# Rows of ones by GpSimd, the first context by the sync queue, and a new order of work in a five-block attention kernel

## The chip, the cores and the metric

The kernel runs on the 8 cores of one Trainium2 chip. Each core computes two of the 16 batches, with the same program and no traffic between cores. The metric is the device time in microseconds of the slowest core. Three runs of the kernel before gave 699.74, 700.59 and 696.85 (median 699.74); a fourth execution was profiled.

## The reference, cut to what matters

```python
x = L0(src=ctx, tgt=x)       # norm(x + self attention), norm(+ cross attention to ctx), norm(+ feed forward)
x = L1(x, ctx)               # norm, causal self attention; norm, cross attention; norm, feed forward
x = L2(x, ctx, mask)         # norm(x + cross attention), scores*m - (1-m)*1e10 before the softmax
x = L3(x, ctx, ctx)          # phi = elu: KV = phi(ctx)^T ctx, attn = phi(x) KV / (phi(x) . sum phi(ctx)), norm(x + attn)

def attention(q_in, kv_in):  # 16 heads of 8; x is (16, 256, 128), ctx is (16, 1601, 128)
    scores = einsum('bhqd,bhkd->bhqk', Q, K) / sqrt(8)
    return einsum('bhqk,bhkd->bhqd', softmax(scores), V) @ wo
```

## The kernel before, in words

There are five blocks of attention for each of a core's two batches: self (0), cross (1), causal self (2), cross (3), masked cross (4). A `Job(p, b)` is block p of batch b. Behind the last block comes the linear attention of L3. The keys of a self attention are 256, of a cross attention 1601.

All of a job's work goes by quads of four heads. The names below are those of the tasks in the code.

- **Queries and keys.** `qproj` and `kproj` project (TensorE), ScalarE adds the bias and writes a float32 copy and a bfloat16 copy; `qsplit` (VectorE) and `ksplit` (VectorE for self, GpSimd for cross, in four chunks of some 400 keys) cut the float32 value into three bfloat16 parts by subtracting and casting (`split_keys`, lines 966 to 971). `qr` and `kr` lay the parts of a quad out as rows by matmuls with `pick_q` and `pick_k` (line 1126). For a cross job the rows of keys are made by DMA instead: three `kstore` (line 937, GpSimd's queue) write the parts to DRAM, and `kspread` (line 1644, GpSimd's queue, two transfers) reads them back into `kx`, tile rows 3 to 50 of each half of 64. Rows 0 to 2 of each half of `kx` hold ones.
- **The ones.** For self keys they come with `kr`. For cross keys VectorE writes a constant into the first rows of `hid` (line 1407), and the task `clear` copies them by DMA from the sync engine into rows 0 to 2 of both halves of both batches' `kx` (line 1032). TensorE waits for it (`keys_set`) before a batch's first cross maxima, and ScalarE before it first uses `hid`.
- **Maxima.** `mx` and `mxt` (line 1167) multiply queries by keys into PSUM; VectorE takes the maximum of each row (lines 1460, 1454, for self 1463), `nm` joins a quad's maxima and GpSimd splits them (lines 1685 to 1692); `mt` (line 1195) sends them to the query rows (`qx` rows 0 to 2, so that the ones take the maximum off each score).
- **Probabilities.** `st` (line 1086) makes scores by keys, ScalarE takes the exponential (line 1283), `pv` (line 1104) multiplies by values, `qc` copies a quad's sums out. A cross quad has 13 such exponentials, a self quad 2.
- **The rest of a block** (`finish_tasks`): `tsu0`, `tsu1` (transposes of the sums, line 1202), `tat`, `op`, norms (`ln`: VectorE's statistics, then GpSimd's power, `nl`: VectorE's scaling at lines 1549 to 1554), `tX`, `f0`, `f1`, `ff`, and `tT` (line 1223), which gives the next job its input.
- **Linear attention**: `load_ctxn` loads the context, then three passes over it make `phi`: `phik1` (GpSimd, a minimum), `phik2` (ScalarE, line 1392, the exponential), `phik3` (VectorE, line 1564); `kv` (line 1243, TensorE, 26 matmuls) multiplies phi by the context, and `la` (line 1249) applies it. There is one `ctx_n` and one `phi`, so batch 1's loading waits for batch 0's `kv`.

The order of work on each engine is written when the program is built. `make_plan` plays all tasks against durations (`stages`), conditions (`after=`), PSUM banks, and a rank (`urgency`, smaller goes first); on each engine it takes the lowest rank among the tasks that could begin within `NEARLY`. What it gives (`ORDER`) is what each engine then runs, strictly in line. Conditions given with `after=` alone hold in the plan; on the chip only the waits in the engines' own code hold. So a number of `URGENCY` moves instructions everywhere.

At the start the sync engine requests x of batch 0, `w_first`, two rows of biases, x of batch 1, then four `clear` transfers, then `w_soon`, rows and x again; ScalarE's queue requests `w_next` and the first context (lines 1285, 1286).

## Time and profile before

| | us |
|---|---|
| median of three runs (lowest, highest) | 699.74 (696.85, 700.59) |
| the profiled execution, its own time | 694.78 |
| span of its slowest core, core 6, from the first to the last instruction | 692.8 |
| busy on core 6: TensorE matmuls, VectorE, ScalarE, GpSimd | 594.6, 532.2, 477.5, 165.4 |
| mean granted clock of TensorE on core 6 | 0.945 |

Times in the trace count from the span's start. Work of one engine is in line: an instruction that waits holds up all behind it. In the timeline, "[3.10 <-issue]" is idle time of the engine ahead of the row and what ended it; "SPq", "ACTq" and "POOLq" are the sequencers that issue DMAs. The granted clock is a share of full speed; 1.00 is 2.4 GHz and 0.50 is 1.2 GHz.

### The profile page before, as it was taken

The numbers are of one execution on the slowest core, as the hardware profiler recorded it, in microseconds if no ns is written. First come the engines' busy times: TensorE is split into PE (matmuls) and PEld (weight loads), VectorE is DVE, ScalarE is ACT, GpSimd is POOL, SyncE is SP. The second block draws the span as 40 slices with busy tenths as digits, with TensorE's granted clock in tenths as the row PEclk, the third lists the DMA queues.
The fourth block names the chain that finished last, engine by engine and source line by source line (L and its number), as shares of the span: only waits on it lengthen the run. The fifth ranks groups of instructions, "written<-read, shape, count | busy, mean of one in ns | idle before, by whom it ended". The sixth has DMA issues, their size and how long they took to land. (4 is left out here: it accounts for less than half of the span.)

```text
span 692.8 us, 16288 instructions; the slowest of 8 cores (682.5 to 692.8 us)
## 1 busy us (share of the span) xinstructions
PE 594.6 (86%) x6305; PEld 278.8 (40%) x6316; DVE 532.2 (77%) x1006; ACT 477.5 (69%) x639; POOL 165.4 (24%) x343
## 2 busy tenths in 40 slices
PE   3978759999895999889999898999999899988971
PEld 2644424333351533434453343543345333433431
DVE  5687386998869567788777969769997799899604
ACT  2669416787784577767766687778878578688780
POOL 4546201063417010101101046255011200311001
PEclk8999866999998899989999999999999999999995
DMA  5245989100458100008300103394039100100000
GB/s 109 79 145 72 147 293 124 22 2 2 145 105 169 40 22 2 1 2 112 80 2 1 49 2 131 116 137 151 2 48 129 26 2 1 50 1 9 2 1 8
DMA packets 12566, 44.04 MB, mean 64 GB/s; under 512 B 1206, under 2 KB 6328, under 8 KB 12362
## 3 DMA queue, kind: packets, MB, share of 16 engines
q0 software_dynamic: 5440, 29.84, 22.7%
q1 hardware_dynamic: 6764, 12.23, 6.5%
q8 instruction: 51, 0.84, 0.5%
q10 hardware_dynamic: 288, 0.95, 0.4%
q14 instruction: 23, 0.19, 0.1%
HBM read 27.67 MB, written 15.04 MB: 62 GB/s over the span
## 5 line engine op out<-in xcount | busy, mean ns | idle before, releaser
L1460 DVE TENSOR_REDUCE part_max<-work 128x1 f32<-128x512 f32 x576 | 358.8, 683 | 53.7 <-PE work L1167 50.2
L1283 ACT ACTIVATE probs<-work 128x1024 f32<-128x1024 f32 (+1 forms) x344 | 338.1, 1026 | 84.8 <-PE work L1086 73.7
L1104 PE MATMUL out_bank<-probs,vx 128*9 128x256 f32 (+1 forms) x2752 | 187.1, 387 | 1.2 <-ACT probs L1283 0.6
L1167 PE MATMUL work<-kx,qx 51*128 51x512 bf16 (+4 forms) x896 | 165.7, 337 | 12.1 <-issue 4.1
L1086 PE MATMUL work<-qx,kx 51*128 51x256 bf16 (+3 forms) x1376 | 131.6, 277 | 26.6 <-ACT probs L1283 12.8
L1086 PEld LDWEIGHTS work<-qx,kx 51*128 51x128 bf16 (+3 forms) x1376 | 55.9, 96 | 96.7 <-issue 32.7
L1167 PEld LDWEIGHTS work<-kx,qx 51*128 51x128 bf16 (+1 forms) x896 | 47.3, 94 | 117.1 <-issue 68.8
L1104 PEld LDWEIGHTS out_bank<-probs,vx 128*9 128x9 f32 (+1 forms) x2752 | 58.5, 91 | 77.1 <-issue 37.5
L1685 POOL CAST max_part<-neg_max 128x8 bf16<-128x8 f32 x40 | 7.9, 197 | 292.2 <-DVE neg_max L1470 226.5
L1302 ACT CAST qx<-work 3x512 bf16<-3x512 f32 x80 | 45.7, 571 | 14.4 <-PE work L1195 13.2
L1463 DVE TENSOR_REDUCE neg_max<-work 128x2 f32<-128x512 f32 x64 | 41.1, 688 | 13.2 <-PE work L1167 7.9
L1126 PE MATMUL work<-q_part,pick_q 128*128 128x256 bf16 x240 | 35.9, 317 | 11.8 <-DVE q_part L1479 10.8
L1338 ACT ACTIVATE qx<-work,ones_q 128x512 bf16<-128x512 f32 x40 | 27.5, 687 | 21.3 <-PE work L1126 18.8
L1699 POOL TENSOR_SCALAR var_eps<-mean_var 128x2 f32<-128x2 f32 x16 | 3.5, 221 | 152.6 <-DVE mean_var L1540 152.6
L1126 PEld LDWEIGHTS work<-q_part,pick_q 128*128 128x128 bf16 x240 | 26.3, 113 | 21.7 <-issue 13.5
L966 POOL TENSOR_TENSOR k_full<-k_full,k_part 128x400 f32<-128x400 f32 (+1 forms) x24 | 22.9, 955 | 22.5 <-ACT k_part L1363 22.2
L1454 DVE TENSOR_REDUCE part_max<-work 128x4 f32<-128x260 f32 x48 | 18.2, 423 | 11.0 <-PE work L1167 11.0
L1488 DVE TENSOR_SCALAR kx<-work,ones_k 128x512 bf16<-128x512 f32 x16 | 12.0, 750 | 12.2 <-PE work L1126 10.2
L968 POOL TENSOR_TENSOR k_part<-k_full,k_part 128x400 bf16<-128x400 f32 (+1 forms) x24 | 21.2, 891 | 0.2
L1511 DVE RECIPROCAL recip<-work 128x16 f32<-128x16 f32 x20 | 5.0, 250 | 20.9 <-PE work L1202 20.7
L1195 PE MATMUL work<-ident_bf,max_part 128*3 128x128 bf16 x320 | 15.6, 218 | 3.6 <-issue 2.4
L1297 ACT COPY quad_out<-out_bank 128x256 f32<-128x256 f32 x28 | 10.5, 375 | 10.1 <-PE out_bank L1104 9.5
(143 smaller groups left out, 535.4 us busy)
## 6 DMA issues: line engine op xcount, KB each, us to landing
kx<-k_parts POOLq DMA_DIRECT2D x12, 1200.8 KB, 19.0
k_parts<-k_part POOLq DMA_DIRECT2D x6, 1200.8 KB, 7.2
k_parts<-k_part POOLq DMA_DIRECT2D x6, 800.5 KB, 4.4
ctx_n<-in_ctxT_dram SPq DMA_DIRECT2D x5, 800.5 KB, 6.7
k_parts<-k_part POOLq DMA_DIRECT2D x6, 400.2 KB, 4.6
w_rest<-in_w_rest_dram SPq DMA_DIRECT2D x2, 930.0 KB, 14.2
phi<-in_mask_dram SPq DMA_DIRECT2D x2, 800.5 KB, 8.0
ctx_n<-in_ctx_dram SPq DMA_DIRECT2D x2, 768.0 KB
```

Of the source, the lines that this page charges most:

```text
L966: ops.tensor_tensor(f, f, part[:, 0, :], ALU.subtract).then_inc(split.sem, 1)
L968: ops.tensor_tensor(part[:, 2, :], f, part[:, 1, :], ALU.subtract).then_inc(split.sem, 1)
L1086: last = nc.tensor.matmul(score[a][0:m, x, :], kx[k, j.b][half, pr, 128 * tl:128 * tl + m], qx[j.b][half, pr, :], start=j.p != CAUSAL, sto ...
L1104: last = nc.tensor.matmul(out_bank[HEAD_SUMS * h4:HEAD_SUMS * h4 + VW, :], vx[k, j.b][0:m, tl, 4 * quad + h4, :], probs[0:m, slot, a, pair ...
L1126: last = nc.tensor.matmul(banks[0][:, SQ * x:SQ * x + SQ], pick[:, 2 * quad + x, c, :, :], src[:, c, :], start=c == 0, stop=c == 2)
L1167: return nc.tensor.matmul(o_, qx[j.b][half, pair, 128 * i:128 * i + 128], kx[k, j.b][half, pair, at:at + n], start=j.p != CAUSAL, stop=sto ...
L1283: nc.scalar.activation(probs[0:m, n % PROB_SLOTS, :, :, :], score, ACT.Exp).then_inc(probs_ready.sem, 1)
L1302: nc.scalar.copy(qx[j.b][HALF * a:HALF * a + 3, 2 * quad:2 * quad + 2, :], bank[HALF * a:HALF * a + 3, :].rearrange("p (h n) -> p h n", h= ...
L1338: nc.scalar.activation(qx[j.b][:, 2 * quad:2 * quad + 2, :].rearrange("p h n -> p (h n)"), bank[:], ACT.Identity, bias=ones_q[:, 0:1]).the ...
L1454: nc.vector.tensor_reduce(part_max[:, slot - 2, a::2, :, MCHUNKS], s[:, 0:2 * QT * MTAIL].rearrange("q (p i n) -> q p i n", p=2, i=QT), AX ...
L1460: nc.vector.tensor_reduce(part_max[:, slot - 2, h4, i, c:c + 1], s[:], AX_X, ALU.max).then_inc(free, 1)
L1463: nc.vector.tensor_reduce(neg_max[:, slot, :, h4:h4 + 1], s[:].rearrange("q (i n) -> q i n", i=QT), AX_X, ALU.max, negate=True).then_inc(f ...
```

## The change

- VectorE's constant and the four `clear` transfers are gone. GpSimd writes the ones by a memset of rows 0 to 66 of a batch's whole `kx` (67 partitions of 6404 float32): for batch 0 at the end of its setup, for batch 1 as a task `ones` in the plan, ahead of the first `kspread`, which in its turn writes rows 3 to 50 of batch 0. TensorE and ScalarE no longer wait for `keys_set`.
- `w_next` and the first context are requested by the sync engine right behind the first loads, no longer by ScalarE.
- In the plan a cross job's second and third `kstore` no longer wait for the store before; the spread waits for all three.
- `FIRST_LEAD` ranks Job(0, 0) 5 lower (sooner), scores and `pv` get 3 and 4 for 4 and 5, the closing rank of a job's last `pv` and `qc` 3 for 2.2, `LATER1`, `BANK_APART` and `EXP_HOLD` have other values, and the plan starts its engines at other times.

```diff
     if name == "load_ctx":
-        return [("act" if j == FIRST_CROSS else "sp", 2 * DMA_ISSUE), ("bus", 5.5), ("dma", DMA_LATENCY)]
+        return [("sp", 2 * DMA_ISSUE), ("bus", 5.5), ("dma", DMA_LATENCY)]
+    if name == "ones":
+        return [("pool", 6.6)]
...
+FIRST_LEAD = 5
-U_ST = 4
-U_PV = 5
+U_ST = 3
+U_PV = 4
-CLOSING = 2.2
+CLOSING = 3
-LATER1 = 1
+LATER1 = 0
-BANK_APART = 0.1
+BANK_APART = 0.3
-EXP_HOLD = 0
+EXP_HOLD = 5
...
-    lead = (BATCH_LEAD if j.b == 0 else 0) + (SELF_LEAD if kind(j) == SELF else 0)
+    lead = (BATCH_LEAD if j.b == 0 else 0) + (SELF_LEAD if kind(j) == SELF else 0) + (FIRST_LEAD if j == Job(0, 0) else 0)
...
-    free["dve"], free["pool"] = 5.0, 15.0
+    free["dve"], free["pool"], free["pe"], free["act"] = 8.2, 15.6, 6.5, 7.1
...
             if label in ("part1", "part2") and kind(j) == CROSS:
-                done_part = [add("kstore", j, int(label[4]), after=parts + done_part)]
+                done_part.append(add("kstore", j, int(label[4]), after=parts))
         if kind(j) == CROSS:
-            add("kspread", j, after=[("kstore", j, 2)] + ([last_scores(old)] if old else []))
+            if j == Job(FIRST_CROSS.p, 1):
+                done_part.append(add("ones", j, after=[("ksplit", FIRST_CROSS, "part2", len(KCHUNK[CROSS]) - 1)]))
+            add("kspread", j, after=done_part + ([last_scores(old)] if old else []))
...
+                elif name == "load_ctx" and j == FIRST_CROSS:
+                    sp.dma_start(w_next[:], t["w_next"]).then_inc(loaded[1], 16)
+                    sp.dma_start(ctx_t, t["ctxT"][j.b]).then_inc(ctx_loaded.sem, 16)
...
-                elif name == "clear":
-                    wait_apart(sp, setup_dve, N_CONST)
-                    for a in range(2):
-                        sp.dma_start(kx[k, j.b][HALF * a:HALF * a + MAX_ROWS, :, :],
-                                     const_bf[:, 0:SK].unsqueeze(1).to_broadcast([MAX_ROWS, NPAIR, SK])).then_inc(keys_set[j.b], 16)
...
-                elif name == "load_ctx" and j == FIRST_CROSS:
-                    nc.scalar.dma_start(w_next[:], t["w_next"]).then_inc(loaded[1], 16)
-                    nc.scalar.dma_start(ctx_t, t["ctxT"][j.b]).then_inc(ctx_loaded.sem, 16)
...
-            step(nc.vector.memset(const_rows, TWO_ONES))
...
+            ones_rows = [kx_flat[CROSS, b][0:HALF + MAX_ROWS, :].bitcast(F32) for b in range(B)]
+            nc.gpsimd.memset(ones_rows[0], TWO_ONES).then_inc(keys_set, 1)
+            pool.wait_ge(keys_set, 1)
...
+                elif name == "ones":
+                    nc.gpsimd.memset(ones_rows[b], TWO_ONES).then_inc(keys_set, 1)
+                    pool.wait_ge(keys_set, 2)
```

Line numbers in the rows of the changed kernel are its own: 1112 is the query projection, 1139 the key projection, 1144 the value projection, 1123 the row matmuls, 1628 the second memset, 1238 `kv`.

**TensorE at the start.** Before, with the row matmuls of queries (`q_part`) and of keys (`k_part`) of Job(0, 0), and the first cross key projection (from `ctx_n`):

```order
L1115 MATMUL work<-x_t,w_first 128x256
L1142 MATMUL work<-x_t,w_first 128x256
L1147 MATMUL work<-w_first,x_t 128x128 x2
L1126 MATMUL work<-q_part,pick_q 128x256 x24
L1126 MATMUL work<-k_part,pick_k 128x256 x12
L1142 MATMUL work<-ctx_n,w_next 128x400
```

The same place in the change:

```order
L1112 MATMUL work<-x_t,w_first 128x256
L1139 MATMUL work<-x_t,w_first 128x256
L1144 MATMUL work<-w_first,x_t 128x128 x2
L1123 MATMUL work<-q_part,pick_q 128x256 x24
L1123 MATMUL work<-k_part,pick_k 128x256 x24
L1139 MATMUL work<-ctx_n,w_next 128x400
```

All 24 row matmuls of the self keys now stand ahead of the first cross projection, where 12 stood.

**GpSimd from the end of the first cross keys to their spread.** Before, the last rows ahead of the spread and the first behind it (`max_part` is `nm`):

```order
L1685 CAST max_part<-neg_max 128x8
L1687 TENSOR_TENSOR max_rest<-neg_max,max_part 128x8
L1690 CAST max_part<-max_rest 128x8
L1692 TENSOR_TENSOR max_part<-max_rest,max_part 128x8
L1644 DMA kx<-k_parts 48x8x1601 x2
L966 TENSOR_TENSOR k_full<-k_full,k_part 128x400
```

In the change:

```order
L1687 TENSOR_TENSOR max_part<-max_rest,max_part 128x8
L936 DMA k_parts<-k_part 128x2x1601
L967 TENSOR_TENSOR k_part<-k_full,k_part 128x400 x3
L967 TENSOR_TENSOR k_part<-k_full,k_part 128x401
L936 DMA k_parts<-k_part 128x1601
L1628 MEMSET kx 67x6404
L1639 DMA kx<-k_parts 48x8x1601 x2
```

Before, two `nm` of Job(0, 0) stand between the second store and the third, and three `nm` of Job(0, 1) between the third store and the spread. Now the four subtractions of the third part stand between the stores, only the memset is between the third store and the spread, and the `nm` of Job(0, 1) are behind it.

**ScalarE and TensorE at the closing.** Before, ScalarE from the cast that follows the last maxima (`probs` are the exponentials):

```order
L1302 CAST qx<-work 3x512 x2
L1297 COPY quad_out<-out_bank 128x256
L1283 ACTIVATE probs<-work 128x1024 x12
L1283 ACTIVATE probs<-work 65x1024
L1297 COPY quad_out<-out_bank 128x256
L1372 COPY att_t<-work 128x256
```

In the change:

```order
L1294 CAST qx<-work 3x512 x2
L1278 ACTIVATE probs<-work 128x1024
L1364 COPY kv_sb<-work 128x129
L1278 ACTIVATE probs<-work 128x1024 x7
L1278 ACTIVATE probs<-work 65x1024
L1278 ACTIVATE probs<-work 128x1024 x4
L1289 COPY quad_out<-out_bank 128x256
L1278 ACTIVATE probs<-work 128x1024 x8
L1278 ACTIVATE probs<-work 65x1024
L1381 ACTIVATE phi<-phi 128x1664
L1289 COPY quad_out<-out_bank 128x256
L1364 COPY kv_sb<-work 128x129
```

There are 22 exponentials behind that cast, where there were 13, and batch 1's pass over `phi` (`phik2`) stands behind the last of them, ahead of the last copy of sums. TensorE's last rows in the change, from the last `pv`:

```order
L1101 MATMUL out_bank<-probs,vx 9x256 x20
L1197 MATMUL work<-ident,quad_out 128x128 x4
L1238 MATMUL work<-ctx_n,phi 128x129 x13
L1197 MATMUL work<-ident,quad_out 128x128 x4
L1202 MATMUL work<-ident,att 128x128 x2
```

Before, the eight transposes of `quad_out` stand together, and both `kv` come ahead of the last maxima. In the change batch 0's `kv` follows right behind the last maxima, and batch 1's stands between the transposes. On VectorE both `phik3`, batch 0's `la` and the norm behind it (`lnC`, `nlC`) have moved behind the last maxima too.

## Rows read from the trace of the kernel before

**Rows 1.** windows view, slowest core: busy us (count), granted clock, DMA share, GB/s.

```profile
60.00:81.50 21.50, 16.03 (x135) 9.78 (x135) 9.76 (x21) 15.86 (x25) 11.95 (x20) 0.92 0.99 137
109.30:128.70 19.40, 17.06 (x176) 6.60 (x174) 17.10 (x30) 14.04 (x16) 0.80 (x4) 0.82 0.77 98
128.70:145.50 16.80, 15.78 (x197) 6.54 (x199) 15.95 (x29) 14.02 (x17) 1.29 (x5) 1.00 0.01 2
576.50:657.30 80.80, 75.17 (x918) 33.34 (x918) 71.76 (x136) 62.04 (x74) 9.72 (x21) 1.00 0.05 14
685.80:690.70 4.90, 0.04 (x1) 0.00 (x0) 3.19 (x12) 0.00 (x0) 0.93 (x2) 0.50 0.00 0
```

**Rows 2.** timeline, start: at us, length, engine, line, operation, count [idle before].

```profile
6.31 2.72 POOL L1623 MEMSET vx<- 128x32 f32 x4
7.23 4.60 ACTq L1286 DMA_DIRECT2D ctx_n<-in_ctxT_dram  x1
14.22 5.28 PE L1126 MATMUL work<-q_part,pick_q 128*128 128x256 bf16 x24 [4.78 <-DVE q_part L1479]
```

**Rows 3.** groups by shape: GpSimd memsets, count | busy us, mean ns.

```profile
L1609 POOL MEMSET causal_k<- 128x512 bf16 x1 | 0.5, 524 | 0.1
L1603 POOL MEMSET ident<- 128x128 f32 x1 | 0.2, 204 | 0.3 <-POOLq L1773 0.3
```

**Rows 4.** timeline: VectorE casts of one shape without and beside GpSimd work.

```profile
13.32 0.29 DVE L1477 CAST q_part<-q_full 128x256 bf16<-128x256 f32 x1
28.13 0.97 POOL L966 TENSOR_TENSOR k_full<-k_full,k_part 128x400 f32<-128x400 f32 x1 [0.77 <-ACT k_part L1363]
28.44 0.81 DVE L971 CAST k_part<-k_full 128x256 bf16<-128x256 f32 x1
```

**Rows 5.** timeline: key stores, key copy, spread, query rows, first cross maxima.

```profile
42.01 0.77 POOL L937 DMA_DIRECT2D k_parts<-k_part  x1 [0.31 <-issue]
49.31 0.59 POOL L937 DMA_DIRECT2D k_parts<-k_part  x1 [0.32 <-issue]
58.02 1.30 POOL L1644 DMA_DIRECT2D kx<-k_parts  x2 [0.37 <-issue]
62.87 0.59 ACT L1355 ACTIVATE k_full<-work,w_first 128x400 f32<-128x400 f32 x1
76.49 3.10 ACT L1338 ACTIVATE qx<-work,ones_q 128x512 bf16<-128x512 f32 x4 [1.33 <-PE work L1126]
81.52 0.61 PE L1167 MATMUL work<-kx,qx 51*128 51x512 bf16 x2 [3.10 <-issue]
```

**Rows 6.** tile view of kx, 50 to 70 us: the two spread transfers.

```profile
DMA to landing us min/median/max: 13.6/18.2/22.7
```

**Rows 7.** timeline around 218 us, and the windows view just behind.

```profile
218.47 5.18 DVE L1554 TENSOR_TENSOR ya<-ya,rows 128x256 f32<-128x256 f32 x1
218.97 0.95 POOL L966 TENSOR_TENSOR k_full<-k_full,k_part 128x401 f32<-128x401 f32 x1
223.80 0.66 PE L1223 MATMUL work<-ident,ya 128*128 128x128 f32 x2 [6.40 <-DVE ya L1554]
220.00:230.00 10.00, 5.65 (x19) 3.58 (x20) 7.55 (x10) 4.00 (x8) 4.07 (x6) 0.56 0.56 186
```

**Rows 8.** source view of L1554: count, then ns min, median and max.

```profile
L1554 DVE TENSOR_TENSOR ya<-ya,rows x12: 424/424/5185, 198.9 to 690.2; 128x256 f32<-128x256 f32 x12
```

**Rows 9.** timeline of the closing and of passes over phi.

```profile
607.63 1.58 ACT L1392 ACTIVATE phi<-phi 128x1664 f32<-128x1664 f32 x1
640.18 1.88 DVE L1564 SCALAR_TENSOR_TENSOR phi<-phi,ctx_n 128x1664 f32<-128x1664 f32 x1
642.21 3.14 PE L1243 MATMUL work<-ctx_n,phi 128*128 128x129 f32 x26 [0.19 <-DVE phi L1564]
660.11 11.94 ACT L1283 ACTIVATE probs<-work 128x1024 f32<-128x1024 f32 x13
673.34 1.07 PE L1202 MATMUL work<-ident,quad_out 128*128 128x128 f32 x8 [0.58 <-ACT quad_out L1297]
```

More of the change, by code:

```diff
@@ L166, in stages @@
         return [("sp", DMA_ISSUE if j.b else 3 * DMA_ISSUE), ("dma", DMA_LATENCY)]
-    if name == "clear":
-        return [("sp", 2 * DMA_ISSUE), ("bus", 6.0), ("dma", DMA_LATENCY)]
     if name == "load_ctx":
-        return [("act" if j == FIRST_CROSS else "sp", 2 * DMA_ISSUE), ("bus", 5.5), ("dma", DMA_LATENCY)]
+        return [("sp", 2 * DMA_ISSUE), ("bus", 5.5), ("dma", DMA_LATENCY)]
     if name == "load_rest":
         return [("sp", 3 * DMA_ISSUE), ("bus", 14.0), ("dma", DMA_LATENCY)]
+    if name == "ones":
+        return [("pool", 6.6)]
     if name == "load_soon":
@@ L243, in stages @@
     assert False, name
+FIRST_LEAD = 5
 U_MX = 1.5
-U_ST = 4
-U_PV = 5
+U_ST = 3
+U_PV = 4
 URGENCY = {"mt": 1,  "nm": 0.5, "qc": 1.5, "mx": U_MX, "mxt": U_MX - 0.5, "st": U_ST,
-           "pv": U_PV, "kv": 1.5, "phik1": 1.5, "phik2": 5, "phik3": 5, "kproj": 5, "vproj": 4}
+           "pv": U_PV, "kv": 1.5, "phik1": 1.5, "phik2": 5, "phik3": 5, "kproj": 5, "vproj": 4, "ones": 7}
 SELF_LEAD = 1
-CLOSING = 2.2
+CLOSING = 3
 LATER = 0
-LATER1 = 1
+LATER1 = 0
 KEYS_FIRST = -6
-BANK_APART = 0.1
+BANK_APART = 0.3
 MAX_WINDOW = 10
 EXP_WINDOW = 0.5
-EXP_HOLD = 0
+EXP_HOLD = 5
 BATCH_LEAD = 0.5
@@ L423, in make_plan @@
             add("qr", j, quad, after=made + ([("begun", ("qr", j, quad - 1))] if quad else []))
-        if j.p == FIRST_CROSS.p:
-            add("clear", j, after=[("load_ctx", FIRST_CROSS)])
         if kind(j) == SELF:
@@ L429, in make_plan @@
             prev = crosses[crosses.index(j) - 1] if j != crosses[0] else None
-            add("load_ctx", j, after=[last_values(prev)] if prev else [("load_x", Job(0, 0))])
+            add("load_ctx", j, after=[last_values(prev)] if prev else [("begun", ("load_x", Job(0, B - 1)))])
             prepare_keys(j, [("load_ctx", j)])
@@ L439, in make_plan @@
                 last = add(name, j, after=[last])
-    add("load_soon", Job(0, 0), after=[("clear", Job(FIRST_CROSS.p, B - 1))])
+    add("load_soon", Job(0, 0), after=[("load_ctx", FIRST_CROSS)])
     waiting[("op", Job(0, 0))].append(("load_soon", Job(0, 0)))
@@ L489, in rows_made @@
     def rows_made(j, quad):
-        return [("qr", j, quad)] + ([("kspread", j), ("clear", Job(FIRST_CROSS.p, j.b))] if kind(j) == CROSS else [("kr", j, quad)])
+        return [("qr", j, quad), ("kspread", j) if kind(j) == CROSS else ("kr", j, quad)]
     def more_maxima(k):
@@ L768, in build @@
         x_nat = [sb(f"x_nat{b}", [128, QT, D]) for b in range(B)]
-        kx = {(k, b): sb(f"kx{k}{b}", [128, NPAIR, KEYS[k]], BF16) for k in KEYS for b in range(B)}
+        kx_flat = {(k, b): sb(f"kx{k}{b}", [128, NPAIR * KEYS[k]], BF16) for k in KEYS for b in range(B)}
+        kx = {kb: tile[:].rearrange("q (p n) -> q p n", p=NPAIR) for kb, tile in kx_flat.items()}
         qx = [sb(f"qx{b}", [128, NPAIR, SQ], BF16) for b in range(B)]
@@ L791, in build @@
         ctx_t = ctx_n[:].rearrange("p c d -> p (c d)")[:, 0:SK]
-        const_rows = hid[0:MAX_ROWS, :, :].rearrange("p c n -> p (c n)")
-        const_bf = const_rows.bitcast(BF16)
         phi = sb("phi", [128, KT, D])
@@ L819, in build @@
         setup_pool, setup_dve, setup_act = sem("setup_pool"), sem("setup_dve"), sem("setup_act")
-        keys_set = [sem(f"keys_set{b}") for b in range(B)]
+        keys_set = sem("keys_set")
         amask_made, amask_stored, ctxn_cleared, mask_all = sem("amask_made"), sem("amask_stored"), sem("ctxn_cleared"), sem("mask_all")
@@ L926, in build @@
         N_SETUP_POOL = 17
-        N_CONST = 1
-        N_SETUP_DVE = N_CONST + 2 + 2 * len(K_PART) + 2
+        N_SETUP_DVE = 2 + 2 * len(K_PART) + 2
         N_IDENT = 4
@@ L1004, in _ @@
                     sp.dma_start(key_mask[0:B, :], t["mask"]).then_inc(mask_all, 16)
-                elif name == "load_ctx" and j != FIRST_CROSS:
+                elif name == "load_ctx":
                     prev = prev_in([a[1] for a in tasks("load_ctx")], j)
@@ L1159, in _ @@
                                 pe.wait_ge(k_spread[j.b].sem, k_spread[j.b].at((j, 3 if masked(j) else 1)))
-                                if same_kind_before(j) is None:
-                                    pe.wait_ge(keys_set[j.b], 2 * 16)
                     rows = ALL_ROWS if masked(j) else MASK_ROW
@@ L1380, in _ @@
                         V(act, prev, "ff")
-                    elif name == "f0":
-                        for b in range(B):
-                            act.wait_ge(keys_set[b], 2 * 16)
                     for x, lab in enumerate("ab"):
```

## The prediction

> **What bounds the kernel now.** I read the windows by stage first, then the start and the closing as timelines, since the totals mix stages with different limits.
>
> In a steady cross quad both VectorE and TensorE are nearly full: from 128.70 to 145.50 they are busy 15.95 and 15.78 of 16.80 us, at a granted clock of 1.00 [rows 1]. No wait stands there to be taken away. The change adds no work to such a quad, and removes none from it, so time can only come from the ends of the program and from single stalls. I looked for those in time order.
>
> At the start the first cross maxima begin at 81.52 [rows 5]. Two things come together just before: the second spread transfer is issued by about 58.7 (the middle of the row at 58.02, two issues in 1.30) and lands 22.7 later [rows 5, 6], at 81.4; the query rows are done at 76.49 + 3.10 = 79.6 [rows 5]. So keys end the wait last, queries 1.8 us earlier. From 60.00 to 81.50 the DMA engines are 0.99 busy, while ScalarE is busy 15.86 of 21.50 [rows 1].
>
> In the middle there is one long stall. At 218.47 an addition of a norm on VectorE took 5.18 us, beside a key subtraction on GpSimd, and TensorE stood idle 6.40 for it [rows 7]; the same line has a median of 424 ns over 12 additions [rows 8]. The clock behind the stall was 0.56 [rows 7].
>
> At the end, after the last maxima, ScalarE has 13 exponentials in line (11.94 us, 0.92 each), then come the second transposes, to 673.34 + 1.07 = 674.41 [rows 9]. The 80.8 us before keep VectorE busy 71.76 and TensorE 75.17 [rows 1].
>
> **The sum.** It is made against the profiled execution, 694.78 us. The median of the runs is 699.74, 1.0071 times that, and I scale by this factor at the end.
>
> *Memset of batch 0.* GpSimd's memsets took 204 ns for 128 elements a partition and 524 for 512 [rows 3]: 0.833 ns an element, so 6404 elements are an estimated 5.4 us (6.6 at the 1.02 ns of the larger row alone). It begins where setup ended, 6.31 + 2.72 = 9.03 [rows 2], and ends about 14.5. GpSimd has nothing else to do then; VectorE has. Its first split of queries would now be ready near 9, as ScalarE no longer spends 4.60 us on the issue at 7.23 [rows 2]. A cast of such a split took 0.29 us alone and 0.81 when a GpSimd subtraction had begun 0.31 earlier [rows 4]: it ended only 0.15 after it. Bounds: the memset holds the cast not at all, or to its end, 0 to 5.5 us. I take 5.5, as the row shows a cast that waited for nearly all that was left of the other engine's instruction. Then the row matmuls of queries begin at 14.5 + 0.8 (the rest of that split) = 15.3, 1.1 later than 14.22 [rows 2]. VectorE's constant and the four `clear` transfers go for nothing: other setup and other loads stand there.
>
> The Trainium skill ("SBUF — State Buffer", section "Who interferes with whom") says that VectorE and GpSimd share one pair of ports under an exclusive lock, which a VectorE cast in a two-port mode and any GpSimd instruction take for the whole instruction, whoever starts first. By that rule the cast waits to the memset's end and the time is my forecast; were there no lock it would be 5.5 us less. The trace agrees for a subtraction, with 0.81 against 0.29 [rows 4]; a memset of this length has not run.
>
> *TensorE at the start.* The 24 row matmuls of queries took 5.28 [rows 2]. Twelve more of keys, an estimated 2.64, now precede the first cross projection, which with the 1.1 above moves some 3.7 us later. The earlier request of the context covers none of it, as the projection waits for TensorE then. The self maxima move earlier for it.
>
> *GpSimd, and the key stores.* The freed stores by themselves change nothing: the code of the stores holds no wait for one another, and the queue is in line. What counts is where they stand in it. The second store is at 42.01 now [rows 5]. In the change four `nm`, not two, come ahead of it, but the maxima these wait for come sooner, and the four last subtractions are gone from ahead of it; I leave it at 42.0 (41 to 44). Then come four subtractions, at most 0.97 each [rows 4], 3.9; stores 0.77 and 0.59 [rows 5]; the memset, 5.4. The spread begins at 42.0 + 0.8 + 3.9 + 0.6 + 5.4 = 52.7, for 58.02 now: −5.3. Gone are the waits of five `nm`, which filled the 16.0 us from 42.01 to 58.02. Its transfers took 13.6 to 22.7 [rows 6]; batch 1's first key stores no longer fall inside, so I take 20.4, between median and largest. Keys land at 52.7 + 0.65 + 20.4 = 73.8.
>
> Queries have to keep up. Fewer instructions of other jobs stand ahead of their rows on ScalarE: three exponentials at 0.92 [rows 9] and eight key copies at 0.59 [rows 5] make 7.5 us, and I set their end at 79.6 − 7.5 + 1.1 = 73.2, beside the keys. The first cross maxima come at 73.8, **−7.7 us**.
>
> *The low clock behind it.* The quad from 109.30 to 128.70 took 19.40 at 0.82, the next 16.80 at 1.00 [rows 1]. With a start that has fewer gaps I take half of the 2.6 back: **−1.3** (0 to −2.6).
>
> *The middle.* Batch 0's norms of block 1 have no key splits between them in the new order of GpSimd, so the stall of 6.40 [rows 7] goes. In its place three splits stand behind a norm of block 2 and four behind one of block 3. Each can cost 0 to 5.18 − 0.42 = 4.8 us. One addition in 12 was long [rows 8], so I price the seven at 7 × 4.8 / 12 = 2.8. Net **−3.6**.
>
> *The closing.* Work is put behind the last maxima. Twenty-two exponentials for 13 are 9 × 0.92 = +8.3, and +11.4 if two passes over phi of 1.58 [rows 9] come between; I take +9.5. Behind them, where 674.41 − 672.05 = 2.36 us led from the last exponential to the second transposes [rows 9], now come, one waiting for the other, 1.58 (`phik2`), 1.88 (`phik3`), 3.14 (batch 1's `kv`) and the second half of 1.07 for the transposes: 7.1, +4.8. Against it, VectorE is rid of two `phik3` at 1.88 [rows 9] and of a norm like that from 685.80 to 690.70, 3.19 busy [rows 1], ahead of the last maxima: 6.95 us of its 71.76. The last maxima come 6.95 sooner at least; with the waits around that work, 4.90 for the norm [rows 1] and the passes in full, 12.5 at most. I take −9. Net **+5.3** (+0.6 to +9.3).
>
> Sum: −7.7 − 1.3 − 3.6 + 5.3 = −7.3. 694.78 − 7.3 = 687.5; times 1.0071, **692.4 us**.
>
> **The rivals.**
>
> *A. The memset doesn't hold the cast.* Then the first block starts up to 5.5 us sooner: 682.0, scaled **686.8**. For it: nothing in the trace shows a memset beside a cast. Against it: the held cast [rows 4] and the addition that took 5.18 beside subtractions [rows 7].
>
> *B. The start's gain is eaten.* The transfers may be what fills the time: DMA is 0.99 busy there at 137 GB/s [rows 1], and batch 1's context and stores move forward as well; or the second memset holds the casts of the cross queries as the first would hold the self ones. Then the first cross maxima stay at 81.5, and neither −7.7 nor −1.3 comes: 696.5, scaled **701.4**, no change that can be told. This is also the case in which the change does not do what it says: the freed stores free nothing in an in-line queue.
>
> *C. Slower: the norms of blocks 2 and 3 collide.* Where splits stand right behind a norm's power on GpSimd, VectorE's additions wait for them. Both new places may cost what 218 us did: 6.40 idle, and in the 10 us behind it at a clock of 0.56, where 5.65 were busy [rows 7], some 2.4 more, 8.8 each. Then 17.6 stands where I put 2.8: 702.3, scaled **707.3**. It is slower by what can be told from 6.8 a place on. For it: the order puts the splits there. Against it: 11 of 12 additions met nothing [rows 8], and batch 0's norms can run while TensorE works on batch 1.
>
> **How the numbers follow.** A measurement of this kernel can tell about 0.5% from no change, 3.5 us: faster is under 696.2, slower over 703.2. The forecast has 0.42, its own range 688 to 697; A 0.22; B 0.22; C 0.14. Faster: 0.40 of the forecast and A's 0.22, 0.62. Same: the rest of the forecast and most of B and a little of C, 0.24. Slower: most of C and B with a dearer closing, 0.14. The range takes in A with a cheap closing (686.8 less the 4.7 between +5.3 and +0.6, 682) and B (702): **682 to 702**; C lies outside.
>
> **What would show it.** In the changed profile: a memset of 67 partitions lasting 5.3 to 6.6 us, with the first cast of queries ending right behind it (rival A: near 10 us); the spread issued at 51 to 54 and the first cross maxima at 72 to 76 (B: over 80); no VectorE addition of 5 us and no 6 us idle of TensorE near 218 (C: one of them near the norms of blocks 2 and 3); the last `mt` some 20 us earlier than 657.3, and 13 to 17 us more from it to the end. I am wrong if the memset takes ten times less or more than this, or if the start's gain is gone by the second block, which would mean that something other than the keys paced those first quads.

## The result: slower by 1.7 per cent, and the profile after

The change was measured at 706.85, 709.93, 706.56 and 711.33 us (median 708.39), the kernel before at 698.30 (median of four). The ratio is 1.0171, with a 95% interval of 1.0127 to 1.0214; like all ratios here it is worked out over fast executions alone (some executions fall into a slower state), and the two medians by themselves would give 1.0144. The forecast was 692.4 with a range of 682 to 702: the time lies outside it, on the other side. In the profiled execution (706.85 us) the slowest core is core 2, with a span of 704.5.

From the page, the busy times of the engines and the granted clock in 40 slices:

```profile
PE 604.9 (86%) x6306; PEld 278.8 (40%) x6316; DVE 526.2 (75%) x1005; ACT 476.9 (68%) x639; POOL 178.1 (25%) x345
PEclk9887887879999999999999999899999999999996
```

VectorE has less work than before (526.2 for 532.2), GpSimd more (178.1 for 165.4). TensorE does as many instructions (6306 for 6305 records) in 604.9 instead of 594.6, at a mean granted clock of 0.940 for 0.945.

The start, as a timeline of core 2 in the changed kernel (columns as in rows 2):

```profile
8.42 5.44 POOL L1615 MEMSET kx<- 67x6404 f32 x1
10.97 0.43 DVE L1462 TENSOR_TENSOR q_full<-q_full,q_part 128x256 f32<-128x256 f32 x1 [3.43 <-ACT q_part L1320]
11.54 2.47 DVE L1465 CAST q_part<-q_full 128x256 bf16<-128x256 f32 x1
14.61 4.45 PE L1123 MATMUL work<-q_part,pick_q 128*128 128x256 bf16 x24 [2.91 <-DVE q_part L1467]
45.21 5.46 POOL L1628 MEMSET kx<- 67x6404 f32 x1
46.70 0.75 DVE L1476 TENSOR_SCALAR kx<-work,ones_k 128x512 bf16<-128x512 f32 x1 [8.71 <-PE work L1123]
51.35 1.30 POOL L1639 DMA_DIRECT2D kx<-k_parts  x2 [0.68 <-POOL kx L1628]
67.78 0.69 PE L1218 MATMUL work<-ident,x_nat 128*128 128x128 f32 x2
74.27 4.04 PE L1123 MATMUL work<-q_part,pick_q 128*128 128x256 bf16 x24
77.05 2.30 ACT L1330 ACTIVATE qx<-work,ones_q 128x512 bf16<-128x512 f32 x3 [0.58 <-PE work L1123]
78.57 0.39 PE L1162 MATMUL work<-kx,qx 51*128 51x512 bf16 x2
```

Three things of the forecast are there as written. The memset takes 5.44 us (5.4 forecast), and the cast ends at 14.01, right behind the memset's end at 13.86. The spread begins at 51.35 (52.7). But the first cross maxima come at 78.57, where 73.8 was forecast and 81.52 stood before [rows 5]. The queries end the wait: their row matmuls fill TensorE from 74.27 to 78.31, ahead of the maxima in its line, and ScalarE writes the last of the four rows until 77.05 + 2.30 = 79.35. The transposes of the first norm stand at 67.78, against 68.73 in the kernel before (core 6). The queries have hardly moved. As medians of the eight cores, the keys land at 74.2 for 78.7, and the first cross maxima come at 77.4 for 78.8.

To see where the rest went I compare both kernels at equal work: the time at which VectorE ends its n-th row maximum out of PSUM (688 in all), then the end of the last exponential and the span; each is the median of the eight cores. At the 160th, 280th and 560th the exponentials still to come agree within one (283 and 282, 219 and 219, 82 and 82), and so do the matmuls by values (2280, 1768, 680); at the last maximum the change has 24 exponentials to come, the kernel before 16.

| us at the n-th maximum | 64 | 104 | 160 | 280 | 560 | 688 | last exponential | end |
|---|---|---|---|---|---|---|---|---|
| before | 110.0 | 136.2 | 173.0 | 303.6 | 554.9 | 650.1 | 667.0 | 687.7 |
| the change | 109.0 | 142.7 | 179.2 | 301.1 | 564.0 | 650.2 | 677.3 | 702.9 |
| difference of the stretch | −1.0 | +7.5 | −0.3 | −8.7 | +11.6 | −9.0 | +10.2 | +4.9 |

The change loses time in two stretches that the forecast did not price: between the 64th and 104th maxima, and between the 280th and 560th.

**The first stretch**, from the windows of the change's core 2, then its sync engine and TensorE there:

```profile
101.00:115.00 14.00, 9.02 (x46) 4.70 (x46) 9.16 (x23) 5.16 (x9) 3.13 (x8) 0.52 0.86 234
115.00:130.00 15.00, 13.22 (x154) 4.98 (x152) 14.12 (x25) 11.59 (x14) 0.81 (x4) 1.00 1.02 189
130.00:145.00 15.00, 12.69 (x100) 4.11 (x102) 10.38 (x18) 7.26 (x10) 0.00 (x0) 0.66 0.12 20
```

```profile
60.45 41.02 SPq L1011 DMA_DIRECT2D ctx_n<-in_ctxT_dram  x2
101.52 0.90 SPq L1000 DMA_DIRECT2D w_rest<-in_w_rest_dram  x2
131.56 0.61 PE L1101 MATMUL out_bank<-probs,vx 128*9 128x256 f32 x7
134.21 0.81 PE L1101 MATMUL out_bank<-probs,vx 128*9 128x256 f32 x9 [2.04 <-issue]
```

TensorE stops for 2.04 us in the middle of one group of 16 matmuls by values, where no engine and no tile is waited for; behind it the clock is 0.66 over 15 us and VectorE does 10.38 of work for 14.12. Just before, DMA is full (1.02). What fills it: the remaining weights and rows (`w_rest`) are requested at 101.52, since the sync engine's queue stands 41.02 us at a context whose place is still in use. In the kernel before, on core 6, that request stands at 84.10:

```profile
84.10 0.92 SPq L998 DMA_DIRECT2D w_rest<-in_w_rest_dram  x2
```

**The second stretch** has a stall like that of [rows 7], in another place. GpSimd, VectorE and TensorE of the change, core 2:

```profile
441.60 0.86 POOL L936 DMA_DIRECT2D k_parts<-k_part  x1
442.48 0.96 POOL L965 TENSOR_TENSOR k_full<-k_full,k_part 128x401 f32<-128x401 f32 x1
442.03 4.57 DVE L1542 TENSOR_TENSOR ya<-ya,rows 128x256 f32<-128x256 f32 x1
446.75 0.66 PE L1218 MATMUL work<-ident,ya 128*128 128x128 f32 x2 [4.57 <-DVE ya L1542]
```

The norm of block 3 of batch 0 meets key splits on all eight cores (4.57 or 4.58 us each). The stall at 218 is gone on all eight.

A stop of TensorE like that in the first stretch stands here as well, near 330, on six cores (2.25 to 2.53 us); the kernel before has no such stop on any core. On core 2:

```profile
332.31 1.41 PE L1101 MATMUL out_bank<-probs,vx 128*9 128x256 f32 x15 [2.53 <-issue]
```

**The closing** of the change, ScalarE from the cast behind the last maxima, and TensorE:

```profile
656.27 1.18 ACT L1294 CAST qx<-work 3x512 bf16<-3x512 f32 x2 [1.16 <-PE work L1190]
659.81 11.27 ACT L1278 ACTIVATE probs<-work 128x1024 f32<-128x1024 f32 x12 [0.17 <-PE work L1083]
671.18 8.38 ACT L1278 ACTIVATE probs<-work 128x1024 f32<-128x1024 f32 x9
679.33 1.71 ACT L1381 ACTIVATE phi<-phi 128x1664 f32<-128x1664 f32 x1
683.10 3.14 PE L1238 MATMUL work<-ctx_n,phi 128*128 128x129 f32 x26 [1.04 <-DVE phi L1552]
686.08 0.60 PE L1197 MATMUL work<-ident,quad_out 128*128 128x128 f32 x4
```

One chain, as the forecast had it: 22 exponentials, the pass over phi, `kv`, the second transposes, which end at 686.68, where 674.41 stood before.

### The profile page after: what moved, and what is told of

The parts are those of the page before. It is cut to its first block, busy times and chain, and to the rows that moved or that the text cites. A ratio compares the mean times of both kernels' runs of the same rounds, so it can differ in the third digit from the quotient of the medians.

```text
span 704.5 us, 16283 instructions; the slowest of 8 cores (693.0 to 704.5 us)
## 1 busy us (share of the span) xinstructions
PE 604.9 (86%) x6306; PEld 278.8 (40%) x6316; DVE 526.2 (75%) x1005; ACT 476.9 (68%) x639; POOL 178.1 (25%) x345
## 4 chain that ended last, share of the span: by engine, by line
PE 52%; DVE 24%; ACT 14%; issue 8%; DMA 1%; POOL 1%; ACTq 0%; DVEq 0%; POOLq 0%; SPq 0%
PE out_bank L1101 16%; DVE part_max L1448 16%; PE work L1162 10%; ACT probs L1278 9%; PE work L1083 7%; PE work L1123 5%; PE work L1144 2%; ACT qx L1294 2%; PE work L1139 1%; PE work L1231 1%; PE work L1224 1%; ACT qx L1330 1%; DVE neg_max L1451 1%; PE work L1176 1%; DMA rows<-in_rows_dram 1%
## 5 line engine op out<-in xcount | busy, mean ns | idle before, releaser
L1278 ACT ACTIVATE probs<-work 128x1024 f32<-128x1024 f32 (+1 forms) x344 | 336.9, 1027 | 95.8 <-PE work L1083 85.2
L1101 PE MATMUL out_bank<-probs,vx 128*9 128x256 f32 (+1 forms) x2752 | 191.4, 392 | 5.3 <-issue 4.6
L1083 PE MATMUL work<-qx,kx 51*128 51x256 bf16 (+3 forms) x1376 | 131.8, 281 | 26.2 <-ACT probs L1278 14.6
L1162 PEld LDWEIGHTS work<-kx,qx 51*128 51x128 bf16 (+1 forms) x896 | 47.2, 95 | 124.4 <-issue 68.2
L1680 POOL CAST max_part<-neg_max 128x8 bf16<-128x8 f32 x40 | 9.4, 235 | 295.2 <-DVE neg_max L1458 236.4
L1123 PE MATMUL work<-q_part,pick_q 128*128 128x256 bf16 x240 | 34.2, 306 | 4.7 <-DVE q_part L1467 3.2
L970 POOL CAST k_part<-k_full 128x400 bf16<-128x400 f32 (+1 forms) x32 | 16.4, 523 | 3.0 <-POOL k_full L965 2.0
```

What stands on the lines that cost most here:

```text
L1083: last = nc.tensor.matmul(score[a][0:m, x, :], kx[k, j.b][half, pr, 128 * tl:128 * tl + m], qx[j.b][half, pr, :], start=j.p != CAUSAL, sto ...
L1101: last = nc.tensor.matmul(out_bank[HEAD_SUMS * h4:HEAD_SUMS * h4 + VW, :], vx[k, j.b][0:m, tl, 4 * quad + h4, :], probs[0:m, slot, a, pair ...
L1123: last = nc.tensor.matmul(banks[0][:, SQ * x:SQ * x + SQ], pick[:, 2 * quad + x, c, :, :], src[:, c, :], start=c == 0, stop=c == 2)
L1162: return nc.tensor.matmul(o_, qx[j.b][half, pair, 128 * i:128 * i + 128], kx[k, j.b][half, pair, at:at + n], start=j.p != CAUSAL, stop=sto ...
L1278: nc.scalar.activation(probs[0:m, n % PROB_SLOTS, :, :, :], score, ACT.Exp).then_inc(probs_ready.sem, 1)
```

## The experiments

Each ratio is to the kernel before, run on the same chip beside it; the columns of the later table are those of the table above.

**Parts or order?** The order of each engine is data, so the two halves of the change can be exchanged. The changed code in the old order:

```diff
+ORDER["sp"] = [t for t in ORDER["sp"] if t[0] != "clear"]
+ORDER["act"] = [t for t in ORDER["act"] if t != ("load_ctx", FIRST_CROSS)]
+ORDER["sp"].insert(2, ("load_ctx", FIRST_CROSS))
+ORDER["pool"].insert(ORDER["pool"].index(("kspread", FIRST_CROSS)), ("ones", Job(FIRST_CROSS.p, B - 1)))
```

> The changed code (ones by GpSimd's memset, context requested by the sync engine, no waits for the ones), but every engine in the order of the kernel before; the second memset stands ahead of the first spread. Theory 'the order costs': the memsets and the loads are nearly free, 697 to 703 us, a ratio to the kernel before of 0.997 to 1.006, although the spread starts some 5 us later than 58. Rival 'the memsets cost' (VectorE's casts held at the start, the spread of keys late by 5.4): first cross maxima at 85 or later on all cores and 704 to 710, a ratio of 1.008 or more.

Measured 699.62, ratio 1.0059 (1.0035 to 1.0083): the upper end of the theory's range, and an interval that reaches the rival's 1.008. The rival's mechanism is there on every core (first cross maxima at 84.85 to 87.90), smaller in the total. GpSimd's and TensorE's timeline, core 2:

```profile
58.09 5.43 POOL L1631 MEMSET kx<- 67x6404 f32 x1
64.20 1.30 POOL L1642 DMA_DIRECT2D kx<-k_parts  x2 [0.68 <-POOL kx L1631]
69.24 0.59 PE L1193 MATMUL work<-ident_bf,max_part 128*3 128x128 bf16 x8 [4.12 <-issue]
87.01 0.61 PE L1165 MATMUL work<-kx,qx 51*128 51x512 bf16 x2 [4.33 <-issue]
```

The second memset delays an `nm` behind it (TensorE idle 4.12) and the spread (idle 4.33).

The code before in the order of the change, with the edits reversed:

> The code before (constant by VectorE, four transfers, context requested by ScalarE's queue), with every engine in the order of the change. Theory 'the order costs': 705 to 712, a ratio of 1.010 to 1.020, with TensorE idle for the norm near 442 and 48 us from the last mt to the end as in the change. Rival 'the memsets cost': back to 698 to 702.

Measured 710.52, ratio 1.0199 (1.0170 to 1.0228), with the addition of 4.57 us on all cores. So the order carries the loss, and in the new order the memsets and the loads cost nothing that can be told.

The second memset behind batch 0's spread instead, still in the old order:

```diff
-ORDER["pool"].insert(ORDER["pool"].index(("kspread", FIRST_CROSS)), ("ones", Job(FIRST_CROSS.p, B - 1)))
+ORDER["pool"].insert(ORDER["pool"].index(("kspread", Job(FIRST_CROSS.p, B - 1))), ("ones", Job(FIRST_CROSS.p, B - 1)))
```

> As the run with the changed code in the old order, but the second memset stands behind batch 0's spread (ahead of batch 1's). If the 5.4 us of memset on the way of the keys made that run slower: the spread starts near 58 again, first cross maxima near 80, and the time is within 2 us of the kernel before (695 to 699). Rival, the first memset and the loads by the sync engine cost as well: 700 or more.

Measured 698.31, ratio 1.0049 (1.0022 to 1.0077). The keys come as the theory has it (first cross maxima at a median of 78.8, as in the kernel before), and up to the 32nd maxima the run equals the kernel before (61.4 both), so the first memset is free in this order. At the 64th it is 114.5 for 110.0: in its new place the second memset meets the scaling of batch 1's first norm on VectorE. Core 4, the slowest:

```profile
96.15 6.15 DVE L1540 TENSOR_SCALAR x_nat<-xa,mean_var,rstd 128x128 f32<-128x128 f32 x2
96.70 5.46 POOL L1631 MEMSET kx<- 67x6404 f32 x1
```

On all eight cores each of the two scalings takes 5.9 to 6.1 us instead of 0.35, and TensorE waits 9.8 to 10.7 us for the norm instead of 4.2 to 5.2.

**The meeting at 442.** GpSimd goes on with splits only when VectorE has finished the norm:

```diff
 if name == "ksplit" and k == CROSS:
+    ahead = ORDER["pool"][ORDER["pool"].index(task) - 1]
+    if (ahead[0], ahead[1]) in (("lnA", Job(3, 0)), ("lnC", Job(2, 0)),):
+        V(pool, ahead[1], ahead[0] + ".b")
     split_keys(pool, nc.gpsimd, j, *task[2:])
```

> The change, but GpSimd waits with the next key split until VectorE has finished the norm, at the two norms (of blocks 2 and 3 of batch 0) behind which the new order puts splits. If the 4.57 us addition and TensorE's idle 4.57 near 442 are contention between the two engines: the addition takes 0.42 to 0.6, that idle time is under 1 us, the time falls by 4 to 7 us against the change (702 to 705). Rival: the splits become late and their keys are waited for, 707 to 710.

Measured 702.51, ratio 1.0083 (1.0058 to 1.0108). The addition on VectorE and the transposes on TensorE:

```profile
442.02 0.42 DVE L1542 TENSOR_TENSOR ya<-ya,rows 128x256 f32<-128x256 f32 x1
442.59 0.41 PE L1218 MATMUL work<-ident,ya 128*128 128x128 f32 x2
```

0.42 for 4.57, and TensorE doesn't wait. One wait of GpSimd, idle 3.51 us for it on every core, is worth 7.1 us of the median span.

**The closing.** Both passes over phi ranked sooner, which changes nothing up to about 570 us:

```diff
-"phik2": 5, "phik3": 5
+"phik2": 1.5, "phik3": 1.5
```

> The change, but the passes over phi rank 1.5 instead of 5, so that both batches' kv come ahead of the last maxima as in the kernel before; the order of every engine up to about 570 us is that of the change. Theory 'the closing costs': the stretch from the last exponential to the end shrinks from 25.6 to about 21, and that from the last maxima to the last exponential from 27 to 17 to 20; 698 to 704 in all. Rival 'the closing is paid back' (what leaves the end is put in front of the last maxima): last maxima 5 to 10 later, total within 3 us of the change, 705 to 711.

Measured 709.37, ratio 1.0181 (1.0151 to 1.0210): the rival. From the last exponential to the end it takes 20.4 instead of 25.6, from the last maxima to that exponential 20.4 instead of 27.1, but the last maxima end at 661.0 instead of 650.2. What leaves the end returns in front of it.

The other part of the closing, the 22 exponentials, by scores of the last block ranked sooner (with the norms first):

```diff
-    return URGENCY.get(name, 0) - lead + later
+    return URGENCY.get(name, 0) - (2.5 if name == "st" and j.p == MASKED else 0) - lead + later
```

> The change with the norms first, and scores of the last block ranked 2.5 sooner, so that 13 exponentials stand behind the last maxima's cast, not 22; the order up to some 540 us is the same. Theory 'the 22 exponentials at the end cost': from equal work at the 560th maxima to the end about 133 as in the kernel before, not 139: 695 to 698, ratio 1.000 to 1.003. Rival 'paid back ahead of the last maxima': 138 to 140 still, 701 to 704.

Measured 731.76, ratio 1.0513 (1.0488 to 1.0539). Both theories fell: 13 exponentials stand at the end now, yet from the 560th maxima on it takes 159, not 133 or 139. The windows of its slowest core:

```profile
564.00:600.00 36.00, 26.99 (x278) 10.48 (x271) 27.14 (x47) 20.09 (x25) 6.03 (x9) 0.80 0.09 24
600.00:640.00 40.00, 36.37 (x346) 19.22 (x342) 26.38 (x55) 24.16 (x30) 6.13 (x7) 0.79 0.08 22
640.00:688.00 48.00, 39.87 (x426) 14.44 (x422) 37.76 (x69) 28.95 (x34) 2.53 (x10) 0.79 0.01 4
```

VectorE, in the change busy 80.9 of the 86.2 us from the 560th to the last maxima (medians), does 91.3 us of work in 124 here, and the clock is 0.8. It waits 26.7 us of the 124 for the matmuls of maxima; in the run with the norms first alone it waits 2.3 from 564 to 642. Scores ranked ahead of maxima starve it.

**The stall at 131.** Batch 1's first spread 20 us later (with the norms first):

```diff
+ORDER["pool"].remove(("kspread", Job(FIRST_CROSS.p, B - 1)))
+ORDER["pool"].insert(ORDER["pool"].index(("nm", FIRST_CROSS, 1)) + 1, ("kspread", Job(FIRST_CROSS.p, B - 1)))
```

> The change with the norms first, and batch 1's first spread issued behind the second maxima of batch 0's first cross block (near 126 instead of 106). Theory: TensorE's idle 2 to 3.6 us near 131, in the middle of a product with the values, is its program waiting behind a full DMA; with DMA empty there it goes, and the quad behind it takes 16.8 instead of 20 or more: 3 to 6 us faster than with the norms first alone (696 to 699). Rival 1: the wait has nothing to do with DMA and stays, 701 to 704. Rival 2: keys of batch 1 come late, slower than 704.

Measured 700.67, ratio 1.0077 (1.0048 to 1.0106), within the noise of the run it builds on. The stall at 131 is gone, but it went along with the transfer: on all eight cores a stop of 1.3 to 2.4 us now begins between 139 and 145. On core 7 the spread and the stop are here:

```profile
129.29 1.37 POOL L1644 DMA_DIRECT2D kx<-k_parts  x2 [0.34 <-issue]
...
142.77 1.04 PE L1103 MATMUL out_bank<-probs,vx 128*9 128x256 f32 x14
146.25 1.01 PE L1103 MATMUL out_bank<-probs,vx 128*9 128x256 f32 x2 [2.43 <-issue]
```

The 104th maxima end 4.3 us sooner, the 160th only 1.5. So the crowd of transfers has to go, not one of them. The weights ahead of the third context on the sync engine's queue:

```diff
+ORDER["sp"].remove(("load_rest", Job(1, B - 1)))
+ORDER["sp"].insert(ORDER["sp"].index(("load_ctx", Job(3, 0))), ("load_rest", Job(1, B - 1)))
```

> The change with the norms first, and the remaining weights and bias rows requested ahead of the third context on the sync engine's queue, near 61 us instead of 101. Theory 'too many transfers from 101 to 130': batch 1's first spread then ends some 5 us sooner, TensorE's idle 2 to 3.6 near 131 goes or falls under 1.2, and the 104th maxima end at 137 to 139 instead of 142.8; 696 to 700 in all. Rival: the first spread of batch 0 (51 to 74) shares the queues with them, first cross maxima come after 82, and the time is 702 or more.

Measured 696.01, ratio 1.0012 (0.9987 to 1.0037). Its core 3, request and windows:

```profile
61.87 0.91 SPq L1002 DMA_DIRECT2D w_rest<-in_w_rest_dram  x2
```

```profile
115.00:130.00 15.00, 13.09 (x152) 5.07 (x150) 13.87 (x25) 11.09 (x12) 0.80 (x4) 0.98 0.87 111
130.00:145.00 15.00, 13.65 (x167) 5.12 (x163) 14.01 (x25) 11.24 (x15) 0.40 (x2) 1.00 0.01 3
```

The clock is 1.00 where it was 0.66, VectorE does 14.01 for 10.38, and no core has a stall of over 1 us near 131 (the one near 330 is still there on six). At the 160th maxima it is 6.7 us ahead of the run with the norms first alone. With these two edits the change is level with the kernel before, so the meeting at 442 and the place of the weights make nearly all of its loss. The norms first, the late spread and the scores ranked sooner were run together as well:

> The change with the three edits together: norms first, batch 1's first spread late, scores of the last block sooner. Theory: the sum of what each gave by itself (7, 2 and 0 to 6 us), 694 to 700, ratio 0.998 to 1.006, not below the kernel before, since the quads behind the first cross block still lose 4 us. Rival: the late spread's stall moves on again and the sum is lost, 701 or more.

Measured 726.52, ratio 1.0430 (1.0403 to 1.0458): the scores' loss outweighs the rest, and it says nothing more.

**The first lead**, back to 0:

```diff
-FIRST_LEAD = 5
+FIRST_LEAD = 0
```

> The change with FIRST_LEAD 0, which changes the order on all engines from the start on. Theory 'the start costs': batch 1's first maxima come 10 us earlier (the 32nd maxima at 62 instead of 73), VectorE's idle 8.7 us near 38 to 47 is gone, and at equal work near 173 us the kernel is 4 to 8 us ahead of the change. The total can't be told, as norms and splits fall differently: 695 to 712. Rival: first maxima later than 80 and no gain at 173.

Measured 726.10, ratio 1.0428 (1.0396 to 1.0459). The theory fell: the 32nd maxima end at 70.1, not 62, the 160th at 181.9. Taking the lead away does not give the start back; as every engine's order changes with it, the run does not tell what the lead itself costs.

**The same meetings in the kernel before.** First the norm at 218 alone, by the same wait for `("lnC", Job(1, 0))`:

> The kernel before, in which GpSimd waits with the key split behind the norm of block 1 of batch 0 (the one at 218 us) until VectorE has finished that norm. If contention made the addition of 5.18 us: it takes 0.42 to 0.6, TensorE's idle 6.40 becomes under 2, and the clock need not fall behind it; 5 to 9 us faster than the kernel before, 688 to 692 for 697. Rival: the splits are then late for their store and the time stays within 2 us.

Measured 692.87, ratio 0.9960 (0.9938 to 0.9981), some 3 us: less than the theory's 5 to 9, more than the rival's 2. The next instruction met the splits in its place. VectorE and TensorE of core 2:

```profile
213.35 2.19 DVE L1474 TENSOR_TENSOR q_full<-q_full,q_part 128x256 f32<-128x256 f32 x1 [1.54 <-ACT q_part L1328]
218.15 4.45 PE L1126 MATMUL work<-q_part,pick_q 128*128 128x256 bf16 x24 [4.30 <-DVE q_part L1479]
```

TensorE waits 4.30 for the query split where it waited 6.40 for the norm. So that split, and one near 541, were kept apart too:

```diff
 if (ahead[0], ahead[1]) in (("lnC", Job(1, 0)),):
     V(pool, ahead[1], ahead[0] + ".b")
+    pool.wait_ge(q_split.sem, q_split.at((Job(2, 0), "part2")))
...
 elif name == "phik1":
     pool.wait_ge(ctxn_loaded.sem, ctxn_loaded.at(j))
+    if b == 0:
+        pool.wait_ge(q_split.sem, q_split.at((Job(4, 1), "part2")))
```

> The kernel before with the norm at 210 first and, besides, GpSimd's key split waiting until VectorE has split the queries of batch 0's causal block, and GpSimd's first pass over phi waiting for the query split of batch 1's last block. If each of these meetings costs TensorE's wait: the 2.19 us subtraction near 213 takes 0.43, TensorE's idle 4.3 there is under 2.5, the one of 2.7 to 3.7 near 541 under 1; 2 to 5 us faster than with the norm first alone, 688 to 691, ratio 0.989 to 0.993. Rival: key splits come late or the time returns in another wait, ratio 0.994 to 1.000.

Measured **683.77, ratio 0.9822 (0.9799 to 0.9846)**, twice what was expected and faster than both kernels. On its slowest core, 0, GpSimd waits, VectorE's subtraction takes 0.42, and TensorE waits 0.97 instead of 4.30:

```profile
223.51 1.00 POOL L966 TENSOR_TENSOR k_full<-k_full,k_part 128x400 f32<-128x400 f32 x1 [5.77 <-issue]
222.05 0.42 DVE L1474 TENSOR_TENSOR q_full<-q_full,q_part 128x256 f32<-128x256 f32 x1 [1.55 <-ACT q_part L1328]
223.52 2.67 PE L1126 MATMUL work<-q_part,pick_q 128*128 128x256 bf16 x23 [0.97 <-DVE q_part L1479]
```

Two more norms of batch 0 kept apart, `("lnA", Job(0, 0))` and `("lnB", Job(1, 0))`:

> The kernel before with splits apart, and two more norms of batch 0 (of block 0 at 65 us and the second of block 1 at 209) finished before GpSimd goes on with splits. Their scalings take 0.34 instead of 0.96 each: up to 1.2 us less on the way to the first cross queries, 0 to 2 us in all: 682 to 684, ratio 0.979 to 0.983. Rival: batch 1's key splits wait and their store comes late, 685 or more.

Measured 683.83, ratio 0.9820 (0.9785 to 0.9855): no further gain that can be told.

The medians of the runs that carry the argument, at equal work:

| us at the n-th maximum | 64 | 104 | 160 | 280 | 560 | 688 | last exponential | end |
|---|---|---|---|---|---|---|---|---|
| changed code, old order | 117.4 | 144.0 | 180.2 | 310.9 | 562.1 | 657.6 | 674.6 | 695.3 |
| change, norms first | 109.1 | 142.8 | 180.4 | 303.1 | 556.4 | 642.7 | 669.7 | 695.8 |
| change, norms first, weights sooner | 109.0 | 137.5 | 173.7 | 296.6 | 550.9 | 636.9 | 664.0 | 690.0 |
| before, norm first | 109.2 | 136.4 | 172.7 | 302.4 | 552.2 | 647.4 | 664.4 | 685.4 |
| before, splits apart | 109.3 | 136.2 | 173.0 | 297.4 | 544.5 | 640.2 | 657.2 | 678.2 |

## Why the prediction was wrong, by its own steps

- **"Memset of batch 0": right in mechanism and length, too dear in the wait.** It lasts 5.44, and the cast is held to its end on all eight cores. But the first projection waits for its rows until 8.77 on core 2, so the cast was held 2.2 us there (on core 0, where it began at 8.72, it took 5.30). The row matmuls begin at 14.4 to 14.6 on every core, for 15.3 forecast. The rule of the Trainium skill ("SBUF — State Buffer", section "Who interferes with whom") agrees with that cast; that section also says that a VectorE instruction with two SBUF inputs contends only with a GpSimd one that reads SBUF, and the subtraction at 10.97 took its usual 0.43 beside the memset.
- **"Queries have to keep up ... I set their end at 73.2": wrong by 6 us, and with it the −7.7.** Keys were ready at 73.8 by forecast and near 74.0 in fact (51.35 + 0.65, and 22.0 to landing). The queries ended at 79.35, for 79.6 before. (The sum stood on core 6, where the first cross maxima came at 81.52, among the latest; by the medians they moved by 1.4 us.) I had counted what left ScalarE's line, but not the chain that feeds it: the first norm's transposes moved by 0.95 us only, though its block's fourth `mt` came 7.3 us sooner (40.8 for 48.1, medians). The gain is eaten in line: VectorE stands 8.71 us for batch 1's row matmuls, and batch 1's maxima and key work stand between batch 0's exponentials and its closing. At the 64th maxima −1.0 was left. Rival B named this outcome for another reason, and the prediction its sign (the start's gain gone by the second block: something other than the keys paced those quads). That it is this chain is read from the rows; no run tests it alone.
- **"The low clock behind it" (−1.3): the wrong sign, +7.2 from the 64th to the 160th maxima.** The step that failed is one that the prediction lacked: the loads behind the first ones on the sync engine's queue. The new order puts batch 1's key work later, so a context's place comes free later, and the weights in line behind it are requested at 101 instead of 84 (95.8 to 102.1 for 79.9 to 84.1 over the cores), into the spread. With the weights moved ahead, 6.7 of it went. What TensorE lacked in that stall is argued, not shown: it stops inside a group of matmuls, and on the seven cores where the stall is over 2 us a 16 KB packet of the queue that loads instructions begins within 1 us of it, before or after, and on the six cores with the stop near 330 within 1.1 us ahead of it, so I take both for code that came late through a full DMA. That the stop near 131 follows the transfers is shown twice. The Trainium skill ("Runtime: NRT & Kernel Launch", section "Instruction fetch mechanics") says that instructions come in 16 KiB blocks by DMA and that the cost of going on to the next one is mostly hidden. If this is that fetch, it is not hidden here: 2.04 us on core 2.
- **"The middle" (−3.6): both halves happened, and the second was under-priced.** The stall at 218 went, and from the 160th to the 280th maxima 8.7 us were gained, near rival C's 8.8 for one place. How much of it is that stall is not shown: kept apart in the kernel before, the meetings there give 6.2 in this stretch (124.4 for 130.6). Of the two new places one collided, on all cores, and took 9.6 us of its stretch (262.9 for 253.3 without it). I had priced it by the frequency of long additions, one in 12; but the fixed order made this meeting on every core alike. Rival C had the mechanism and was right at one of its two places; that its 707.3 is so near the time is luck, as it kept the start's whole gain and paid for two meetings.
- **"The closing" (+5.3): right in its three terms.** They were −9, +9.5 and +4.8; they measured −9.0, +10.2 and +4.9. The 9.5 and 4.8 came as the chain that was forecast. The −9 was chosen between 6.95 and a 12.5 that the rows it names do not make up (4.90 and two passes of 1.88 are 8.66), and counted VectorE alone: from the 560th to the last maxima VectorE is busy 80.9 us for 87.4 (medians of the cores), but TensorE 77.7 for 88.5 as well, and which of the two gave the time is not shown. What the closing rests on stays open too: undoing the place of phi pays nothing, and scores ranked sooner cost 29 us, so no run shows a cheaper closing in this order.
- **The parts:** that freed stores do nothing by themselves is not contradicted; no run tests it alone. What the prediction lacked is what the second memset meets: in the old order it delays an `nm` and the keys, or, placed later, holds a norm's scaling on VectorE (0.6% and 0.5%); in the new order nothing that can be told, where the instructions of VectorE beside it read PSUM and take 0.75.

The sum: −7.3 was forecast, and +15.2 stands in the table's last column. Of the 22.5 between them the start makes 6.7, the stretch with the crowd of transfers 8.5 (6.7 of which went with the weights moved), the middle 6.5, the closing 0.8.

## What to carry to other kernels

A change of order is judged by who meets whom: list for each long run of one engine's instructions what the other engine does at that moment, and treat a meeting that the order makes certain at its full price, not at its frequency. A request that waits in a DMA queue moves all behind it into another stage, so every queue that the order touches has to be followed to its next busy stretch. Where two engines meet, one wait of the engine that has time is cheap: three such waits made the old kernel 1.8% faster.

## What the runs showed of the hardware that I had not expected

An addition on VectorE beside a chain of key splits can be held for longer than any one GpSimd instruction: the addition from 442.03 to 446.60 spans the four GpSimd instructions from 442.48 on, each under 1 us, and in the kernel before one took 5.18 [rows 7]. With the chain held back behind it, it took 0.42. The same splits made a subtraction of queries take 2.19 instead of 0.42. What begins and ends such a wait is not shown: all three began while GpSimd issued a key store (at 441.60, at 218.10 in the kernel before, and at 212.89), which the edits move along with the splits, and the subtraction of 2.19 ended at 215.54, inside a GpSimd subtraction that ran from 215.12 to 216.29.

A memset of GpSimd, which reads nothing, held the cast of queries (2.47 for 0.29) and, in the run with the late memset, the scalings of a norm (6.08 for 0.35, until the memset's end, although they too began during the issue of a store, 0.55 ahead of the memset). It did not hold a subtraction with two inputs (0.43).

When TensorE stops in mid-stage, more than the stop is lost: near 131 it stood 1.2 to 3.6 us on the eight cores, and behind that the clock was at 0.50 for 3 to 14 us, while VectorE did 10.38 us of work in 15 (core 2).
